# Image loads in fewer parts: a binarised convolution with group norm in front

**Trace summary.** The page is one execution under the profiler, slowest core; times in us unless marked ns, Lnnn a source line. Parts: engine busy times, 40 slices in busy tenths (PEclk is TensorE's granted clock), DMA queues, the critical chain, the costliest instruction groups (busy, mean ns, idle before and its releaser), DMA issues.

```text
span 61.7 us, 698 instructions; the slowest of 8 cores (58.5 to 61.7 us)
## 1 busy us (share of the span) xinstructions
PE 42.3 (68%) x218; PEld 39.6 (64%) x218; DVE 46.8 (76%) x63; ACT 32.4 (52%) x57; POOL 39.8 (64%) x55
## 2 busy tenths in 40 slices
PE   0069940016999999899989799999959929290000
PEld 0069920016999999899989598989939728270000
DVE  0000062980869999999999999988999999999940
ACT  2700000004799321889999997649999650707000
POOL 5890000000399994299999999999999998191400
PEclk9999999555555699999999999999999999999955
DMA  0675799999999999743123075054482556099883
GB/s 0 77 232 66 218 256 327 315 318 318 319 354 332 315 304 325 310 163 136 51 84 130 2 302 216 5 197 193 194 331 100 197 226 269 22 398 360 338 306 136
DMA packets 5909, 13.50 MB, mean 219 GB/s; under 512 B 784, under 2 KB 3088, under 8 KB 5904
## 3 DMA queue, kind: packets, MB, share of 16 engines
q1 hardware_dynamic: 5760, 13.44, 64.4%
q10 hardware_dynamic: 144, 0.00, 0.1%
HBM read 7.01 MB, written 6.42 MB: 218 GB/s over the span
## 4 chain that ended last, share of the span: by engine, by line
DVE 33%; POOL 24%; PE 18%; DMA 15%; ACT 3%; issue 2%; SPq 1%; ACTq 0%
DVE image L455 16%; DMA image<-x 15%; POOL image L257 14%; PE conv_ps L532 9%; DVE conv_top L445 7%; DVE packed L437 5%; PE conv_ps L546 5%; POOL conv_top L270 5%; DVE chunk_stats L419 4%; POOL std L240 4%; PE small_ps L525 2%; PE small_ps L519 1%; PE small_ps L526 1%; ACT dev_sq L311 1%; ACT rounded L345 1%
## 5 line engine op out<-in xcount | busy, mean ns | idle before, releaser
L546 PE MATMUL conv_ps<-packed,taps 128*128 128x392 f32 x144 | 29.2, 354 | 3.3 <-DVE packed L437 3.2
L546 PEld LDWEIGHTS conv_ps<-packed,taps 128*128 128x128 f32 x144 | 26.0, 190 | 4.8 <-DVE packed L437 4.8
L419 DVE BATCH_NORM_STATS2 chunk_stats<-image 128x6 f32<-128x448 f32 x28 | 15.6, 609 | 11.5 <-DMA image<-x 11.5
L257 POOL TENSOR_TENSOR image<-image,scaled 128x392 f32<-128x392 f32 (+1 forms) x9 | 13.6, 1529 | 2.9 <-ACT scaled L353 2.9
L437 DVE SCALAR_TENSOR_TENSOR packed<-sign 128x392 fp32r<-128x392 f16 (+3 forms) x11 | 12.5, 1132 | 0.5 <-ACT sign L332 0.5
L532 PE MATMUL conv_ps<-group_avg 128*128 128x128 f32 x48 | 10.2, 406 | 3.6 <-POOL minus_avg L228 3.6
L532 PEld LDWEIGHTS conv_ps<-group_avg 128*128 128x128 f32 x48 | 9.8, 314 | 3.6 <-POOL minus_avg L228 3.6
L240 POOL TENSOR_TENSOR std<-g_var,half 128x1 f32<-128x1 f32 x4 | 2.9, 736 | 13.3 <-ACT g_var L316 13.3
L345 ACT ACTIVATE rounded<-conv_ps 128x392 f32<-128x392 f32 (+1 forms) x11 | 7.1, 641 | 7.0 <-PE conv_ps L546 7.0
L455 DVE SCALAR_TENSOR_TENSOR image<-conv_top,scale,image 128x784 f32<-128x784 f32 (+1 forms) x6 | 9.2, 1536 | 0.1
L257 POOL TENSOR_TENSOR image<-image,conv_top 128x392 f32<-128x392 f32 (+1 forms) x5 | 8.2, 1636 | 0.3
(11 more groups left out here) (31 smaller groups left out, 20.5 us busy)
## 6 DMA issues: line engine op xcount, KB each, us to landing
image<-x SPq DMA_DIRECT2D x11, 448.0 KB, 11.3
out<-image SPq DMA_DIRECT2D x10, 392.0 KB, 2.5
out<-image SPq DMA_DIRECT2D x12, 196.0 KB, 2.0
image<-x SPq DMA_DIRECT2D x6, 224.0 KB, 10.1
w_raw<-weight SPq DMA_DIRECT2D x1, 576.0 KB, 10.1
bias<-bias ACTq DMA_DIRECT2D x1, 0.5 KB, 7.6
```

Source lines behind the costliest of these rows:

```text
L257: nc.gpsimd.tensor_tensor(x_i, x_i, scaled_half(i, bottom, chunks), ALU.add).then_inc(out_ready[i, p, bottom], 1)
L419: ins = nc.vector.bn_stats(chunk_stats[i][:, c, :], image[i][:, stats_pixels(i, (c, c + 1))])
L546: ins = nc.tensor.matmul(conv_ps[:, banks(i, (c, c + 1)).start, 0:CHUNK], taps[:, t, :], window, start=t == 0, stop=t == TAPS - 1, skip_gr ...
```

**Starting point.**

| | before |
|---|---|
| time, median of 3 runs | 63.21 us (63.06 to 63.26) |
| span of the profiled execution, slowest core (core 1) | 61.7 us |
| spans of the 8 cores in it | 58.5 to 61.7 us |
| VectorE (DVE) busy | 46.8 us, 76% |
| TensorE (PE) busy | 42.3 us, 68% |
| GpSimd (POOL) busy | 39.8 us, 64% |
| ScalarE (ACT) busy | 32.4 us, 52% |
| idle time of VectorE before `bn_stats`, ended by a load | 11.5 us, 3 times |
| image loads | 11 of 448 KB and 6 of 224 KB |
| chain that ended last, by engine | DVE 33%, POOL 24%, PE 18%, DMA 15% |

**Task.**

```python
def _gn(v, G=32, eps=1e-05):            # group norm, 4 channels a group
    g = v.reshape(B_, G, C_ // G, H_, W_)
    m = jnp.mean(g, axis=(2, 3, 4), keepdims=True)
    s = jnp.var(g, axis=(2, 3, 4), keepdims=True)
    return ((g - m) / jnp.sqrt(s + eps)).reshape(v.shape)

def _L0_conv_ref(x, weight, bias0):     # x (32, 128, 56, 56), weight (128, 128, 3, 3), f32
    ba = jnp.sign(x + bias0)
    scaling = jnp.mean(jnp.abs(weight), axis=(1, 2, 3), keepdims=True)
    bw = jnp.sign(weight) * scaling
    return conv(ba, bw, stride 1, padding 1)

x = x + _L0_conv_ref(_gn(x), weight, bias0)
```

**Modification.** Image 0 is loaded in three parts of 4, 2 and 1 stretches, the others in two parts of 4 and 3. The weights are still issued right behind the last part of image 0. VectorE waits for a whole part before the first `bn_stats` in it, and its order of work is written anew for the fewer parts.

```diff
-LOADS = [[(0, 2), (2, 4), (4, 5), (5, 6), (6, 7)]] + [[(0, 2), (2, 4), (4, 6), (6, 7)]] * (IMAGES - 1)
-WEIGHTS_AFTER = (0, 4)
+LOADS = [[(0, 4), (4, 6), (6, 7)]] + [[(0, 4), (4, 7)]] * (IMAGES - 1)
+WEIGHTS_AFTER = (0, 2)
...
             stats(0, 0)
             stats(0, 1)
             stats(0, 2)
-            stats(0, 3)
-            stats(0, 4)
             aggregate(0)
             stats(1, 0)
+            pack(0, 0)
+            pack(0, 1)
             stats(1, 1)
-            pack(0, 0)
-            stats(1, 2)
-            pack(0, 1)
-            stats(1, 3)
             pack(0, 2)
             aggregate(1)
             stats(2, 0)
+            make_scale()
             stats(2, 1)
-            make_scale()
-            stats(2, 2)
             take_top(0, 0)
-            stats(2, 3)
             take_top(0, 1)
             aggregate(2)
             pack(1, 0)
             stats(3, 0)
             pack(1, 1)
             stats(3, 1)
-            stats(3, 2)
-            stats(3, 3)
             pack(1, 2)
```

**Predicted.** The prediction took the kernel to be bound, where the change acts, by image 0's arrival and the serial chain behind it: 63.2 + 0.85 + 0.1, about 64.1 us, set to 64.0 us for gaps on less loaded cores, range 62.9 to 64.7 us.

**Effect.** New time over old: 1.0359, so slower.

| | before | after |
|---|---|---|
| time, median | 63.14 us (63.04 to 63.26, 4 runs) | 65.62 us (65.0 to 65.66, 4 runs) |
| ratio after / before | | 1.0359 (95% interval 1.0296 to 1.0422) |
| span of the profiled execution, its slowest core | 61.7 us (core 1) | 63.8 us (core 4) |
| idle of VectorE before `bn_stats`, ended by a load | 11.5 us, 3 times | 13.5 us |
| VectorE busy | 46.8 us | 47.0 us |

What follows compares the result with a forecast made beforehand.

Steps and rivals of the forecast that it cites:

- Image 0's first wait: VectorE on image 0: two stretches that filled the wait now stand behind it, +1.15 us; net +0.85 us at the aggregation.
- the 0.3 us for larger transfers: Loads of image 0: one issue less ahead and larger packets may land the bytes sooner, estimated 0.3 us for both.
- The merged statistics of image 1 save nothing: VectorE on image 1: merging its statistics gains no time, since the `pack` there waits for signs.
- The first `take_top` behind three stretches of image 2 instead of one: VectorE ahead of GpSimd's first scaling: 1.1 us less one stretch, mostly covered by GpSimd's late start; +0.1 us.
- 0.1 us taken off, as cores with less load had gaps that hide a part: Sum of about 64.1 us lowered to 64.0 us, since less loaded cores had gaps late in image 0.

**Why the prediction was wrong.**

The forecast was 64.0 us, in a range of 62.9 to 64.7 us; the kernel takes 65.62 us, from 63.14 us. The direction was right and the size was not: +0.8 us was forecast, +2.5 us came.

**The main cause is the new order of VectorE's work: a `pack` now meets a GpSimd addition that holds it, and a stretch more stands ahead of the first `take_top`. Waiting for larger parts gave the smaller share.** With every load and every wait as before and only the order changed, the kernel takes 64.8 us against 63.08 us beside it (+1.7 us). Making the waits coarse on top of that, with the transfers still small, gives 65.58 us (+0.78 us), and that is the time of the whole change. The other way round, the loads of the change with the old order took 64.26 us (+1.2 us, with a 95% interval that still holds no change), and the new order on top adds 1.4 us.

The traces split the order's part. From the end of image 0's aggregation to GpSimd's first scaling of a top, on the core that ends last, it is 13.75 us before, 13.73 us with the loads alone, 14.66 us with one `pack` moved up, and 15.13 us with the whole order, whatever the loads. So the moved `pack` gives 0.91 us of the order's 1.38 us, and the rest of the order 0.47 us; up to that point the two orders differ by one thing, the stretch of image 2 moved ahead of the first `take_top`. From that first scaling to VectorE's end it is 32.0 to 32.1 us in every one of these kernels, so what the change does later (more stretches of image 3 ahead of a `pack`, for one) costs nothing that shows.

- *Image 0's first wait: +1.15 us for two stretches that no longer fill the wait, less 0.3 us for an earlier landing, +0.85 us.* The mechanism held, and the size about: the coarse waits measured +0.78 us on top of the order, and the core that ends last has its first aggregation 0.43 us later in the trace of after, and 0.33 to 0.74 us later in three other kernels that wait for such parts. But the 0.3 us for larger transfers isn't seen: 17 small loads with coarse waits took 65.58 us and 9 large ones 65.62 us. The Trainium skill, DMA: Bandwidth & Descriptors, section Rules for kernel authors, asks for at least 1 MiB a DMA for the most bandwidth; here transfers of 896 KB against 448 KB, both below that, bring nothing that shows.
- *The merged statistics of image 1 save nothing, since the `pack` waits for signs, and no cost is put beside them.* This is the step that failed. The forecast gave the new order of `stats` and `pack` over image 1 a cost of nothing; it costs 0.9 to 1.1 us between the two aggregations, because the second `pack` of image 0 (`pack(0, 1)`) now stands beside GpSimd's additions over the weights. Here are both engines on core 1, before:

```profile
19.65 1.60 POOL L251 TENSOR_TENSOR w_abs<-w_abs 128x512 f32<-128x512 f32 x1
20.04 0.61 DVE L419 BATCH_NORM_STATS2 chunk_stats<-image 128x6 f32<-128x448 f32 x1
20.57 0.60 DVE L419 BATCH_NORM_STATS2 chunk_stats<-image 128x6 f32<-128x448 f32 x1
21.10 0.57 DVE L437 SCALAR_TENSOR_TENSOR packed<-sign 128x392 fp32r<-128x392 f16 x1
21.33 0.95 POOL L251 TENSOR_TENSOR w_abs<-w_abs 128x256 f32<-128x256 f32 x1
```

and the same on core 1, after:

```profile
16.45 1.49 DVE L437 SCALAR_TENSOR_TENSOR packed<-sign 128x504 fp32r<-128x504 f16 x1
17.48 1.59 POOL L251 TENSOR_TENSOR w_abs<-w_abs 128x512 f32<-128x512 f32 x1
17.87 1.63 DVE L437 SCALAR_TENSOR_TENSOR packed<-sign 128x392 fp32r<-128x392 f16 x1
19.15 0.94 POOL L251 TENSOR_TENSOR w_abs<-w_abs 128x256 f32<-128x256 f32 x1
```

Before, two `bn_stats` ran beside GpSimd's addition at their usual 0.6 us, and the pack came as it ended. After, the pack meets the addition, takes 1.63 us in place of 0.57 us (1.63 us as well on core 2, whose VectorE ends last), and the statistics follow it. It is counted as busy time, so no view of waits names it. Moving that one pack in the kernel before set the aggregations 10.60 us apart in place of 9.73 us; leaving GpSimd's sums out as well brought the two packs to 0.69 and 0.57 us and the distance to 8.97 us. The Trainium skill, SBUF — State Buffer, section Who interferes with whom, says that a VectorE instruction with two SBUF inputs contends with a GpSimd instruction that reads SBUF but not with one that only writes it, and that a VectorE instruction with at most one SBUF input, outside the two-port modes, doesn't contend. The trace agrees: the pack reads two slices of `sign` and took 1.63 us beside the addition, `bn_stats` reads one tile and took 0.60 us beside it, and beside memsets, which read nothing, the packs took 0.69 and 0.57 us. The same section says that whoever issues first gets the shared ports for the whole instruction, and the trace fits: GpSimd's addition started first at 17.48 us and ended at 19.07 us, the pack at 19.50 us. The trace of before already had the sign of it: a first pack of 1.64 us for 504 columns, and 0.69 us for the same shape of image 1.
- *The first `take_top` behind three stretches of image 2 instead of one: +0.1 us.* The mechanism was right, the count was wrong and the term too small. Before, two stretches stood between the scale and `take_top`, so one is added: it starts 3.63 us behind the second aggregation in place of 3.10 us. In the four kernels with the new order from there on, VectorE ends 36.3 us behind the second aggregation, and 35.9 to 36.0 us in the three without it that keep GpSimd's sums: +0.36 us in the medians of the cores (0.47 us by the cut above, on the cores that end last), with GpSimd waiting 0.41 us for that `take_top`. Nor was GpSimd without slack: before, the result was ready at 27.00 us and taken at 27.38 us, so a part of the 0.53 us was absorbed.
- *0.1 us taken off, as cores with less load had gaps that hide a part.* No run shows it: the slowest core sets the time, and on it VectorE took the last five stretches of image 0 without a gap.
- *The late landing of image 1's first part,* which the chain after begins with, wasn't named in the forecast and adds nothing that shows. With the loads alone VectorE idled 3.83 us for it on the core that ended last, and the aggregations stayed 9.87 us apart. With the whole change, core 4 idled 4.37 us for it, and its aggregations are 11.56 us apart against 10.82 us on core 2. But core 4 had its first aggregation 0.73 us earlier, so both end together: on core 4 the late data hold VectorE, on core 2 the `pack` does.

The cuts of the traces give 0.43 + 1.10 + 0.36 = 1.9 us, the times 2.5 us. Two things may make up most of the remaining 0.6 us. The span runs 2.6 us past the last VectorE instruction on core 4 after, and 2.3 us on core 1 before. And the profiled execution before, with a span of 61.7 us, was not a median one: a run of the same kernel with a longest span of 61.7 us took 63.44 us, 0.3 us above the median of 63.14 us (an estimate, as that run was made beside an experiment).

**What to carry to other kernels.**

A new order of an engine's instructions can cost time though the work is the same: look at what the neighbour engine does at each new place, and put instructions with one SBUF input, not those with two, beside GpSimd's long ones. A duration above that of the same shape elsewhere in the trace (here 1.63 us against 0.57 us) can be a wait in disguise. And when a change bundles loads, keep their size apart from the wait: here the coarse wait cost 0.8 us, as the work that had filled the gap came behind it, whether the transfers were small or large. Last, a gain needs the right path: with GpSimd's sums left out VectorE reached the second aggregation 0.75 us sooner behind the first than before the change, and the kernel was no faster (63.45 us against 63.44 us), as the chain ran through TensorE.

**What the runs showed that was not expected.**

- The hold goes both ways: with the pack of 784 columns running from 22.13 us in the kernel before, GpSimd's addition of 128 columns at 22.35 us took 1.08 us, and 0.46 us in its next turn.
- A pack that comes later can be cheaper: with the loads of the change and the old order, the first pack on the core that ends last stood behind image 1's late data and took 0.67 us in place of 1.64 us, as GpSimd's product over the weights had ended. The second aggregation followed the first after 9.87 us, only 0.14 us more than before.
- The first two stretches of image 0 reached the 8 cores at 4.4 to 8.3 us in one execution of the kernel before, and the core with the latest data was the slowest in it.
